# Eight-core convolution block: the third set of W1 in zps at the start, and the second copy of x loaded behind the second couple

## The chip, the cores and the metric

The kernel runs on all eight cores of one Trainium2 chip. Each core takes one image of the batch, and nothing is exchanged between cores. The metric is the device time of the slowest core, in microseconds. The kernel before took 322.55 us in the median of three runs (322.47 to 322.95).

## The reference, cut to what matters

```python
def reference(x, w1, b1, w2, b2, cweight):          # x: (8, 64, 256, 256) float32
    v = group_norm(x, groups=32, eps=1e-5)           # 2 channels in a group, over the whole image
    h = einsum('bchw,oc->bohw', v, w1) + b1          # 64 -> 256 channels
    h = gelu(h)                                      # exact form
    y = einsum('bchw,oc->bohw', h, w2) + b2          # 256 -> 64 channels
    y = patches_4x4(y)                               # per channel, each 4x4 patch
    y = irfft2(rfft2(y) * complex(cweight))          # a fixed 16x16 linear map per channel
    return x + unpatch(y)
```

The statistics of the group norm need the whole image before a single value can be normalised. The last step is a linear map of the 16 positions of a patch, one map per channel, so it is done as a product with a 16x16 matrix.

## The kernel before, in words

**Stages.** A core first loads its image (16.8 MB) into SBUF and takes the statistics while it arrives. Then it normalises, multiplies by W1, applies Gelu, multiplies by W2, transposes, convolves and adds x, all in one pipeline that ends with the stores. The image is kept as 64 chunks of 128 partitions by 512 values (two pixel halves of 64 channels). Two chunks are a couple, so there are 32 couples.

**The load.** SyncE (SP) issues the image in 18 pieces, fifteen of four chunks and then one of two and two of one (`PIECES`), at most four in flight: piece p is issued when piece p-4 has landed (L172). Behind the last piece it issues four transfers of the second copy of x (`load_sums(0)` to `load_sums(3)`, L175), 512 KB each, in another layout called xo. They go into a tile of their own, `sums`, and are the summands of the last addition. After that SP waits for finished additions, stores them and loads further parts of xo (L188 and the lines below it). The wait for xo is in `add_x` of VectorE.

**The statistics.** VectorE (DVE) runs one statistics instruction per chunk (L323) as the pieces land, then a few small ones for the groups (`moments`), GpSimd (POOL) takes the reciprocal root (L214), and DVE normalises the first two couples (L295).

**Warming.** TensorE (PE) issues 7, 7 and 5 products whose result nobody reads (`WARM`, L406): the first 7 behind piece 14, the next 7 behind the last piece, and 5 behind the mean. Each is two matmul records.

**The pipeline on PE.** W1 gives 256 channels, cut in four sets of 64. Unit u is set `u % 4` of couple `u // 4`, 128 units in all. `mm1(u)` is the product with W1 (eight matmul records, L359), `gelu(u)` is one instruction of ScalarE (ACT, L221) that reads the product out of PSUM into `hid`, `mm2(u)` is the product with W2 (eight records, L372) and adds up over the four sets of a couple. PE runs two units ahead (`LAG = 2`): mm1(0), mm1(1), mm1(2), mm2(0), mm1(3), mm2(1), mm1(4), mm2(2) and so on. Its order is the order written, and a wait holds all that stands behind it.

**PSUM.** It has eight banks of 512 float32 values. `hps` holds two products of W1, two banks each; `yps` and `zps` have two banks each. `mm1(u)` writes half `u % 2` of hps and so waits until `gelu(u - 2)` has read it. The sum of W2 goes to yps, except for couples 1 and 3 (`Y_IN_Z`), which use zps; from couple 4 on zps belongs to the convolution (L395). Ahead of the pipeline zps holds the convolution's taps, which ACT reads before the warming begins.

**The rest of a couple.** ACT copies the sum of W2 to SBUF (L231), DVE transposes it chunk by chunk (L302, which counts up `transposed`), and after eight chunks PE convolves (L395, 32 records for one part n, one part behind each couple from couple 4 on). DVE adds part n to xo (`add_x(n)`, L310), five couples behind the first. `convolve(n)` waits for `add_x(n - 1)`, which frees zps. The last four parts are convolved at the end into hps, yps and zps.

Of the kernel before, what the change touches and what calls it, by code (L numbers as in the profile page):

```python
# [10 lines left out]
ACT = mybir.ActivationFunctionType  # L11
# [35 lines left out]
TWO = 2  # L47
# [3 lines left out]
Y_IN_Z = (1, 3)  # L51
KEPT = 4
IN_FLIGHT = 4


def filter_tables():
# [25 lines left out]
def program(nc, x, xo, smalls, out):  # L82
    ctx = ExitStack()
    with ctx:  # L84
# [63 lines left out]
        def channel(b, l, i):  # L148
            return image[i * C:(i + 1) * C, b * BATCH:(b + 1) * BATCH, l * BLK:(l + 1) * BLK]

        def y_of(j):

            return zps[:] if j in Y_IN_Z else yps[:]

        def z_of(n):
# [11 lines left out]
        @block.sync  # L167
        def _(sp):
            def load(piece):
                first, chunks = LOADS[piece]  # L170
                of = slice(first, first + chunks)
                sp.dma_start(image[:, of], x[:, of]).then_inc(x_in[piece % IN_FLIGHT], 16)  # L172

            def load_sums(n):
                sp.dma_start(sum_of(n), xo[:, n]).then_inc(xo_in[n % SUMS], 16)  # L175

            for piece in range(IN_FLIGHT):
                load(piece)
            for piece in range(IN_FLIGHT, len(LOADS)):

                sp.wait_ge(x_in[piece % IN_FLIGHT], 16 * (piece // IN_FLIGHT))
                load(piece)
            for n in range(GROUPS):
                load_sums(n)
            for n in range(LAST):

                sp.wait_ge(z_added, n + 1)
                sp.dma_start(out[:, n], sum_of(n)).then_inc(x_out[n % SUMS], 16)  # L188
                if 1 <= n <= GROUPS:

                    sp.wait_ge(x_out[n - 1], 16)
                    load_sums(n - 1 + GROUPS)
                if n % GROUPS == GROUPS - 1:
                    for m in range(n + GROUPS + 1, min(n + 2 * GROUPS, LAST) + 1):
                        load_sums(m)
            for i in range(NI):

                sp.wait_ge(z_added, LAST + 1 + i)
                sp.dma_start(out[:, LAST, i], sum_of(LAST)[:, i]).then_inc(x_out[LAST % SUMS], 16)
            for k in range(SUMS):  # L200

                sp.wait_ge(x_out[k], 16 * ((LAST + 1) // SUMS + (NI - 1 if k == LAST % SUMS else 0)))
# [13 lines left out]
        @block.scalar  # L216
        def _(act):
            def gelu(u):

                act.wait_ge(mm1_done, u + 1)  # L220
                nc.scalar.activation(hid[:, u % KEPT], hps[:, u % 2], ACT.Gelu,  # L221
                                     bias=b1[:, u % SETS:u % SETS + 1]).then_inc(gelu_done, 1)

            def copy_y(j):

                act.wait_ge(mm2_done, j + 1)
                if j >= 2:

                    act.wait_ge(transposed, TWO * (j - 1))
                if j < COUPLES - 1:  # L230
                    nc.scalar.activation(ysb[:, j % 2], y_of(j), ACT.Identity,  # L231
                                         bias=b2[:, 0:1]).then_inc(ycopied, TWO)
                else:
                    for a in range(TWO):
                        nc.scalar.activation(ysb[:, j % 2, a], yps[:, a], ACT.Identity,  # L235
                                             bias=b2[:, 0:1]).then_inc(ycopied, 1)

            act.dma_start(small[:], smalls).then_inc(small_in, 16)

            act.wait_ge(nhalf_ready, 1)  # L240
            nc.scalar.activation(spare[:], nhalf[:], ACT.Gelu)

            act.wait_ge(small_in, 16)
            act.wait_ge(taps_ready, 1)
            taps = zps[:, 0].rearrange("p (l o) -> p l o", o=POS)
            places = wconv[:].rearrange("p l (a o q) -> p a q l o", a=CH, o=POS)
            for n in range(SEL):
                last = nc.scalar.activation(places[:, n // 2, n % 2], taps, ACT.Copy, scale=sel[:, n:n + 1])  # L248
            last.then_inc(wconv_ready, 1)

            for u in range(LAG):
                gelu(u)
            for u in range(LAG, COUPLES * SETS + LAG):
                if u < COUPLES * SETS:
                    gelu(u)
                j, s = divmod(u - LAG, SETS)
                if s == SETS - 1:
                    copy_y(j)
# [81 lines left out]
        @block.tensor  # L340
        def _(pe):
            T = nc.tensor

            def tiles():

                for i in range(NI):
                    for a in range(TWO):
                        h = i if a == 0 else 1 - i
                        yield a, i, h, slice(i * C, (i + 1) * C), slice(h * C, (h + 1) * C)

            def mm1(u):
                j, s = divmod(u, SETS)
                if s == 0:
                    pe.wait_ge(normed, TWO * (j + 1))
                if u >= 2:

                    pe.wait_ge(gelu_done, u - 1)
                for a, i, _, own, there in tiles():
                    last = T.matmul(hps[there, u % 2, i], w1[own, s * C:(s + 1) * C], image[own, TWO * j + a],  # L359
                                    start=True, stop=True)  # L360
                last.then_inc(mm1_done, 1)

            def mm2(u):
                j, s = divmod(u, SETS)

                pe.wait_ge(gelu_done, u + 1)
                if j > 1 and s == 0:

                    pe.wait_ge(ycopied, TWO * (j if j > Y_IN_Z[-1] + 1 else j - 1))
                y = y_of(j)  # L370
                for a, i, h, own, there in tiles():
                    last = T.matmul(y[own, h], w2[there, s], hid[there, u % KEPT, i],  # L372
                                    start=s == 0, stop=s == SETS - 1)
                if s == SETS - 1:
                    last.then_inc(mm2_done, 1)

            def convolve(n):

                b, g = divmod(n, GROUPS)
                if g == 0:  # L380
                    pe.wait_ge(transposed, BATCH * (b + 1))
                if n == 0:
                    pe.wait_ge(ycopied, TWO * (Y_IN_Z[-1] + 1))
                if 1 <= n < FIRST_LAST:

                    pe.wait_ge(z_added, n)
                if n == LAST:

                    pe.wait_ge(z_added, FIRST_LAST)
                z = z_of(n)  # L390
                for j in range(GROUP):
                    m, h = divmod(j, HALVES)
                    for i in range(NI):
                        l = g * GROUP + j
                        last = T.matmul(z[h * C:(h + 1) * C, i, m * N:(m + 1) * N],  # L395
                                        wconv[i * C:(i + 1) * C, l], channel(b, l, i), start=True, stop=True)
                last.then_inc(z_ready, 1)

            pe.wait_ge(small_in, 16)
            pe.wait_ge(scaled_ready, 1)  # L400
            T.matmul(zps[:, 0], alpha, scaled[:].rearrange("p l o -> p (l o)"),  # L401
                     start=True, stop=True).then_inc(taps_ready, 1)

            def idle(products):
                for _ in range(products):
                    T.matmul(hps[0:C, 0, 0, 0:P], wconv[:, 0], wconv[:, 1:3].rearrange("p l c -> p (l c)"),  # L406
                             start=True, stop=True)

            pe.wait_ge(wconv_ready, 1)
            long_load = PIECES.index(2) - 1  # L410
            pe.wait_ge(x_in[long_load % IN_FLIGHT], 16 * (long_load // IN_FLIGHT + 1))
            idle(WARM[0])

            last_load = len(LOADS) - 1
            pe.wait_ge(x_in[last_load % IN_FLIGHT], 16 * (last_load // IN_FLIGHT + 1))
            idle(WARM[1])

            pe.wait_ge(nmean_ready, 1)
            idle(WARM[2])
            for u in range(LAG):  # L420
                mm1(u)
            for u in range(LAG, COUPLES * SETS + LAG):
                if u < COUPLES * SETS:
                    mm1(u)
                mm2(u - LAG)
                j, s = divmod(u - LAG, SETS)
                n = j - BATCH // TWO
                if s == SETS - 1 and 0 <= n:
                    convolve(n)

            pe.wait_ge(ycopied, CHUNKS)
            for n in range(FIRST_LAST, BATCHES * GROUPS):
                convolve(n)
# [46 lines left out]
```

## Time and profile before

| | us |
|---|---|
| median of three runs | 322.55 |
| lowest and highest run | 322.47, 322.95 |
| the profiled execution's own time | 322.04 |
| its span, slowest core (core 3) | 320.3 |
| spans of the eight cores | 318.3 to 320.3 |
| PE busy | 258.5 (81%) |
| ACT busy | 178.6 (56%) |
| DVE busy | 168.0 (52%) |
| DMA queue of SP | 50.34 MB, 48.8% of 16 engines |

Times in the profile are microseconds from the first instruction of a core. The span is shorter than the time by what lies around it (322.04 less 320.3, 1.74 us). "Busy" counts the time in which an engine runs an instruction; a row of the timeline merges equal instructions (x16 means sixteen of them), gives their start and length, and in brackets the idle time of the engine before them and what ended it. Matmul records are pipelined: the length of a group of them is up to a fifth of a microsecond more than the distance to the next group's start.

### The profile page before, as it was taken

To read this page: it belongs to the slowest core of one execution; us is meant where nothing else is said; L and a number is where in the kernel's file an instruction comes from. 1 tells how busy PE (TensorE), PEld (TensorE's weight loads), DVE (VectorE), ACT (ScalarE), POOL (GpSimd) and SP (SyncE) were. 2 spreads that over 40 slices of the span, in tenths; PEclk is the share of its full clock that TensorE was granted. 3 is DMA by queue.
4 is the path that set the end of the run, shared out by engine and by line. 5 is a ranking of instruction groups with operands and counts; after the bars stand their busy time and mean duration, and the time that the engine had idled before them with its cause. 6 is when DMAs were issued, how large, how long until landed. Compare 5 with 4: busy or idle time off the path is not lost.

```text
span 320.3 us, 6901 instructions; the slowest of 8 cores (318.3 to 320.3 us)
## 1 busy us (share of the span) xinstructions
PE 258.5 (81%) x3112; PEld 122.2 (38%) x3112; DVE 168.0 (52%) x243; ACT 178.6 (56%) x167; POOL 1.9 (1%) x6
## 2 busy tenths in 40 slices
PE   0200002799999999999999999999999999999973
PEld 0000002433334444444444444444444444444453
DVE  0687989803444554444444444444445555555455
ACT  1300000078776667777766777777776677776620
POOL 0100000000000000000000000000000000000000
PEclk9999999999999999999999999999999999999989
DMA  7999999600000144892284129312921481157127
GB/s 182 307 334 340 346 342 311 242 2 0 2 2 0 68 140 134 209 315 112 78 203 198 68 71 261 134 65 87 276 101 65 107 289 68 65 122 277 68 113 282
DMA packets 12125, 51.13 MB, mean 160 GB/s; under 512 B 1344, under 2 KB 1344, under 8 KB 10176
## 3 DMA queue, kind: packets, MB, share of 16 engines
q1 hardware_dynamic: 11952, 50.34, 48.8%
q8 instruction: 24, 0.39, 0.5%
q10 hardware_dynamic: 144, 0.36, 0.4%
q14 instruction: 5, 0.04, 0.0%
HBM read 33.91 MB, written 16.78 MB: 158 GB/s over the span
## 4 chain that ended last, share of the span: by engine, by line
PE 77%; DMA 16%; DVE 3%; issue 1%; ACT 1%; DVEq 0%; SPq 0%; POOLq 0%
PE hps L359 34%; PE yps L372 32%; DMA image<-x 16%; PE zps L395 7%; PE zps L372 2%; DVE stats L323 1%; PE hps L395 1%; DVE image L302 1%; DVE image L310 0%; ACT hid L221 0%; DVE image L295 0%; SPq L172 0%; ACT ysb L235 0%; DVE members L269 0%; POOLq L84 0%
## 5 line engine op out<-in xcount | busy, mean ns | idle before, releaser
L221 ACT ACTIVATE hid<-hps,small 128x1024 f32<-128x1024 f32 x128 | 142.6, 1115 | 116.0 <-PE hps L359 116.0
L359 PE MATMUL hps<-image,small 64*64 64x512 f32 x1024 | 135.5, 589 | 0.8 <-DVE image L295 0.5
L302 DVE STREAM_TRANSPOSE image<-ysb 128x512 f32<-128x512 f32 x64 | 62.5, 1048 | 128.8 <-ACT ysb L231 126.4
L372 PE MATMUL yps<-hid,small 64*64 64x512 f32 x960 | 127.0, 589 | 0.0
L372 PEld LDWEIGHTS yps<-hid,small 64*64 64x64 f32 x960 | 39.7, 133 | 63.5 <-issue 62.8
L359 PEld LDWEIGHTS hps<-image,small 64*64 64x64 f32 x1024 | 42.5, 133 | 52.6 <-issue 50.6
L323 DVE BATCH_NORM_STATS2 stats<-image 128x6 f32<-128x512 f32 x64 | 39.3, 680 | 15.7 <-DMA image<-x 15.7
L406 PE MATMUL hps<-wconv 128*64 128x128 f32 x38 | 6.3, 329 | 42.3 <-DMA image<-x 40.6
L395 PEld LDWEIGHTS zps<-image,wconv 64*64 64x64 f32 x928 | 29.2, 133 | 14.1 <-issue 14.1
L231 ACT ACTIVATE ysb<-yps,small 128x1024 f32<-128x1024 f32 x29 | 32.1, 1107 | 0.1
L395 PE MATMUL zps<-image,wconv 64*64 64x128 f32 x928 | 31.3, 269 | 0.0
L295 DVE TENSOR_SCALAR image<-image,nmean,rstd 128x512 f32<-128x512 f32 x64 | 30.8, 523 | 0.8 <-POOL rstd L214 0.8
L310 DVE TENSOR_TENSOR image<-zps,image 128x1024 f32<-128x1024 f32 x20 | 24.0, 1198 | 0.0
L406 PEld LDWEIGHTS hps<-wconv 128*64 128x64 f32 x38 | 5.4, 169 | 44.5 <-issue 42.1
L401 PE MATMUL zps<-scaled,small 96*128 96x512 f32 x2 | 2.0, 1128 | 11.3 <-POOL scaled L208 11.3
L310 DVE TENSOR_TENSOR sums<-zps,sums 128x1024 f32<-128x1024 f32 x8 | 9.6, 1196 | 0.0
L248 ACT ACTIVATE wconv<-zps,small 128x512 f32<-128x512 f32 x4 | 2.4, 690 | 10.8 <-PE zps L401 10.8
L372 PE MATMUL zps<-hid,small 64*64 64x512 f32 x64 | 8.3, 589 | 0.0
L395 PE MATMUL hps<-image,wconv 64*64 64x128 f32 x64 | 3.6, 411 | 2.0 <-DVE image L302 2.0
L401 PEld LDWEIGHTS zps<-scaled,small 96*128 96x128 f32 x2 | 0.5, 314 | 11.3 <-issue 11.3
L372 PEld LDWEIGHTS zps<-hid,small 64*64 64x64 f32 x64 | 2.4, 133 | 4.4 <-issue 4.4
L395 PEld LDWEIGHTS hps<-image,wconv 64*64 64x64 f32 x64 | 3.2, 212 | 2.2 <-issue 2.2
(29 smaller groups left out, 18.4 us busy)
## 6 DMA issues: line engine op xcount, KB each, us to landing
image<-x SPq DMA_DIRECT2D x15, 1024.0 KB, 12.5
image<-xo SPq DMA_DIRECT2D x24, 512.0 KB, 9.3
out<-image SPq DMA_DIRECT2D x23, 512.0 KB, 3.2
sums<-xo SPq DMA_DIRECT2D x8, 512.0 KB, 8.5
out<-sums SPq DMA_DIRECT2D x8, 512.0 KB, 3.8
image<-x SPq DMA_DIRECT2D x1, 512.0 KB, 11.4
image<-x SPq DMA_DIRECT2D x2, 256.0 KB, 7.9
out<-image SPq DMA_DIRECT2D x2, 256.0 KB, 3.0
```

What stands on the lines that cost most here:

```text
L221: nc.scalar.activation(hid[:, u % KEPT], hps[:, u % 2], ACT.Gelu, bias=b1[:, u % SETS:u % SETS + 1]).then_inc(gelu_done, 1)
L231: nc.scalar.activation(ysb[:, j % 2], y_of(j), ACT.Identity, bias=b2[:, 0:1]).then_inc(ycopied, TWO)
L248: last = nc.scalar.activation(places[:, n // 2, n % 2], taps, ACT.Copy, scale=sel[:, n:n + 1])
L295: V.tensor_scalar(image[:, c], image[:, c], nmean[:], rstd[:], ALU.add, ALU.mult).then_inc(normed, 1)
L302: V.transpose(turned(TWO * j + a), ysb[:, j % 2, a]).then_inc(transposed, 1)
L310: V.tensor_tensor(part, z_of(n), part, ALU.add).then_inc(z_added, 1)
L323: V.bn_stats(stats[:, HALF_CHUNK * c:HALF_CHUNK * (c + 1)], image[:, c])
L359: last = T.matmul(hps[there, u % 2, i], w1[own, s * C:(s + 1) * C], image[own, TWO * j + a], start=True, stop=True)
L372: last = T.matmul(y[own, h], w2[there, s], hid[there, u % KEPT, i], start=s == 0, stop=s == SETS - 1)
L395: last = T.matmul(z[h * C:(h + 1) * C, i, m * N:(m + 1) * N], wconv[i * C:(i + 1) * C, l], channel(b, l, i), start=True, stop=True)
L401: T.matmul(zps[:, 0], alpha, scaled[:].rearrange("p l o -> p (l o)"), start=True, stop=True).then_inc(taps_ready, 1)
L406: T.matmul(hps[0:C, 0, 0, 0:P], wconv[:, 0], wconv[:, 1:3].rearrange("p l c -> p (l c)"), start=True, stop=True)
```

## The change

It has two parts. `h_of(u)` now says where the product of unit u goes: unit 2 (`LAG`) into zps, all others into the halves of hps in turn, with the index shifted by one from unit 3 on. The waits follow: units 0 to 2 wait for no Gelu, units 3 and 4 wait for gelu(0) and gelu(1), and from unit 5 on each waits for the Gelu two units back, as before. And SP waits, between the last piece of the image and the four loads of xo, until four chunks are transposed (`QUIET = 2` couples).

```diff
+QUIET = 2
...
+        def h_of(u):
+
+            return zps[:] if u == LAG else hps[:, (u if u < LAG else u - 1) % 2]
+
...
                 load(piece)
+            sp.wait_ge(transposed, TWO * QUIET)
             for n in range(GROUPS):
                 load_sums(n)
...
                 act.wait_ge(mm1_done, u + 1)
-                nc.scalar.activation(hid[:, u % KEPT], hps[:, u % 2], ACT.Gelu,
+                nc.scalar.activation(hid[:, u % KEPT], h_of(u), ACT.Gelu,
                                      bias=b1[:, u % SETS:u % SETS + 1]).then_inc(gelu_done, 1)
...
-                if u >= 2:
-
-                    pe.wait_ge(gelu_done, u - 1)
+                if u > LAG:
+
+                    pe.wait_ge(gelu_done, u - (2 if u <= 2 * LAG else 1))
+                h = h_of(u)
                 for a, i, _, own, there in tiles():
-                    last = T.matmul(hps[there, u % 2, i], w1[own, s * C:(s + 1) * C], image[own, TWO * j + a],
+                    last = T.matmul(h[there, i], w1[own, s * C:(s + 1) * C], image[own, TWO * j + a],
                                     start=True, stop=True)
```

## Rows read from the trace of the kernel before

**Rows 1.** The page: busy time, and the chain by engine and by line.
```profile
PE 258.5 (81%) x3112; PEld 122.2 (38%) x3112; DVE 168.0 (52%) x243; ACT 178.6 (56%) x167; POOL 1.9 (1%) x6
...
PE 77%; DMA 16%; DVE 3%; issue 1%; ACT 1%; DVEq 0%; SPq 0%; POOLq 0%
```
**Rows 2.** Spans and granted clock of the cores.
```profile
core 3: 320.3 us, clock 0.994
core 4: 319.6 us, clock 0.998
```
**Rows 3.** The chain on core 3, in order of time: start us, us, what.
```profile
41.51 12.27 DMA image<-x
...
61.35 1.01 DVE image L295 x2
...
63.56 1.12 ACT hid L221
...
69.25 0.86 PE yps L372 x8
...
71.83 0.86 PE hps L359 x8
```
**Rows 4.** Timeline of PE, core 3: start us, us, operation [idle before <-releaser].
```profile
60.64 1.30 PE L406 MATMUL hps<-wconv 128*64 128x128 f32 x10 [1.71 <-DVE nmean L291]
62.41 1.95 PE L359 MATMUL hps<-image,small 64*64 64x512 f32 x16 [0.46 <-DVE image L295]
64.73 1.09 PE L359 MATMUL hps<-image,small 64*64 64x512 f32 x8 [0.38 <-ACT hid L221]
65.64 1.04 PE L372 MATMUL yps<-hid,small 64*64 64x512 f32 x8
66.50 1.04 PE L359 MATMUL hps<-image,small 64*64 64x512 f32 x8
```
**Rows 5.** Timeline of ACT, core 3, the first Gelus.
```profile
63.56 2.12 ACT L221 ACTIVATE hid<-hps,small 128x1024 f32<-128x1024 f32 x2 [47.69 <-PE hps L359]
65.89 1.12 ACT L221 ACTIVATE hid<-hps,small 128x1024 f32<-128x1024 f32 x1 [0.20 <-PE hps L359]
```
**Rows 6.** Timelines of SP and DVE, core 3: xo's issues, last statistics, transposes, first addition.
```profile
50.78 2.58 SPq L175 DMA_DIRECT2D sums<-xo  x4
...
53.80 4.85 DVE L323 BATCH_NORM_STATS2 stats<-image 128x6 f32<-128x512 f32 x8 [0.73 <-DMA image<-x]
...
80.05 1.93 DVE L302 STREAM_TRANSPOSE image<-ysb 128x512 f32<-128x512 f32 x2 [4.16 <-ACT ysb L231]
...
102.44 1.20 DVE L310 TENSOR_TENSOR sums<-zps,sums 128x1024 f32<-128x1024 f32 x1
```
**Rows 7.** Issues of xo by their line, core 3.
```profile
DMA to landing us min/median/max: 5.5/9.2/13.4
```
**Rows 8.** Windows, core 3: us, engines busy, PEclk, DMA share, GB/s.
```profile
0.00:53.80 53.80, 2.05 (x2) 0.50 (x2) 36.48 (x66) 3.91 (x6) 1.29 (x5) 1.00 0.96 309
...
53.80:57.20 3.40, 3.23 (x15) 2.86 (x15) 3.40 (x6) 0.00 (x0) 0.00 (x0) 1.00 0.99 301
57.20:63.00 5.80, 3.63 (x32) 2.87 (x36) 4.63 (x15) 0.00 (x0) 0.56 (x1) 1.00 0.73 272
...
130.00:138.00 8.00, 8.00 (x104) 3.70 (x97) 3.91 (x5) 5.72 (x6) 0.00 (x0) 1.00 0.90 212
```
**Rows 9.** Timeline of PE and DVE, core 4, around the warming.
```profile
53.23 3.22 PE L406 MATMUL hps<-wconv 128*64 128x128 f32 x14 [40.14 <-DMA image<-x]
57.35 5.21 PE L406 MATMUL hps<-wconv 128*64 128x128 f32 x24 [0.90 <-DMA image<-x]
...
60.72 2.83 DVE L295 TENSOR_SCALAR image<-image,nmean,rstd 128x512 f32<-128x512 f32 x6 [0.77 <-POOL rstd L214]
62.49 1.95 PE L359 MATMUL hps<-image,small 64*64 64x512 f32 x16
```
**Rows 10.** Timeline of PE, last convolutions: core 3, then core 4.
```profile
309.58 3.60 PE L395 MATMUL hps<-image,wconv 64*64 64x128 f32 x64 [1.95 <-DVE image L302]
...
309.66 1.98 PE L395 MATMUL hps<-image,wconv 64*64 64x128 f32 x64 [1.95 <-DVE image L302]
```
**Rows 11.** Window in core 3's last convolutions.
```profile
310.00:311.00 1.00, 1.00 (x25) 1.00 (x21) 0.48 (x1) 0.00 (x0) 0.00 (x0) 0.50 0.07 16
```

## The prediction

> **What bounds the kernel now.** I read the page's busy times and chain first. PE is the busiest engine and has 77% of the chain, the image's load has 16% [rows 1]. So there are two phases, a load that PE waits for and a pipeline that PE fills, and whatever PE loses between them is paid in full. Then the spans: core 3 is the slowest, core 4 is 0.7 us behind it [rows 2], so a gain counts only if the slow cores have it. Then the chain in order of time [rows 3]: the last long step of the load ends at 53.78, statistics and moments follow, the first couple is normalised from 61.35, and from the first product on the chain is PE with one break, a Gelu of 1.12 us at 63.56. From there to the final drain the chain is PE. In the timeline of PE that break is an idle time of 0.38 us before the third product of W1, ended by ACT [rows 4]. Last I read SP's issues of xo and the rates around them [rows 6, 8], and the tail of two cores [rows 10, 11].
>
> **Part one, unit 2 into zps.** Removed: the wait of mm1(2) for gelu(0). No instruction is added or dropped. The idle time understates what it costs, since the 1.95 us of the sixteen records before it include a drain that the next group would overlap. Counted by starts: mm1(0) starts at 62.41, and a group after an idle engine takes 0.91 to the next start (64.73 to 65.64), a group in a run takes 0.86 (65.64 to 66.50) [rows 4]. So mm1(1) starts at 63.32 and PE could start mm1(2) at 64.18. Before, mm2(0) starts at 65.64. After, it would start at 64.18 + 0.86 = 65.04, if its own wait, gelu(0), has ended. The first two Gelus run from 63.56 for 2.12, the first for 1.12 [rows 3, 5], so gelu(0) ends at 64.68, 0.36 ahead. Gain: 65.64 - 65.04 = 0.60 us.
>
> What is late next? mm1(3) at 65.90 waits for gelu(0), over since 64.68. mm2(1) at 66.76 waits for gelu(1), over at 65.68. gelu(2) can start when ACT is free, 65.72, and ends near 66.84; mm2(2) comes at 68.48. gelu(3) starts when mm1(3) is through, near 67.0, and ends near 68.1; mm2(3) comes at 70.2. None is late. Couple 1's sum goes into zps from mm2(4), near 71.3 after the change, and gelu(2) has read zps by 66.84. From unit 5 on waits and distances are those of before, where PE ran on without idle time: 69.25 to 71.83 is three groups of 0.86 [rows 3]. So PE, and all that hangs on it up to the last store, moves 0.60 us ahead, and the break is the same on core 4, since its ACT and PE do the same work there. If mm2(0) took the wait over instead, the gain would be lost only for a Gelu over 0.36 us longer than measured. I take 0.60; the lower bound of the gain is the idle time, 0.38.
>
> **Part two, xo behind the second couple.** SP is moved past nothing else: the four issues wait, and behind them on SP stands only the wait for the first addition. The fourth transpose ends at 80.05 + 1.93 = 81.98, less 0.60, so 81.4. Four issues take 2.58, the last of them goes out near 84.0, and a load of xo lands at most 13.4 us after its issue [rows 6, 7]: all four by 97.4. The first addition runs at 102.44, so 101.8 after the change, and needs only the first. The cover is over 4 us for the last load and, by the longest landing, 101.8 - 81.4 - 13.4 = 7 us for the one that is needed; without it each microsecond would go into the end, since the second convolution waits for that addition. Does the traffic hurt the pipeline where it now falls? In a window with the DMA engines at 0.90, PE was busy 8.00 of 8.00 us [rows 8]. I cost it at nothing.
>
> What it may give lies in the load. On core 3 xo is issued at 50.78, before the last pieces have landed. But it stands behind them in SP's queue. By 53.80 the core had moved 309 x 53.8 = 16.6 MB [rows 8], less than the 16.8 MB of the image alone, so hardly any of xo was ahead of piece 14, whose landing at 53.78 sets the statistics [rows 3, 6]. On its own core the change frees nothing there. In the next stretch 301 x 3.4 = 1.0 MB moved, half the 2.1 MB of xo was surely still to come [rows 8], and only the last pieces can profit. On core 3 they have time: eight statistics run without a break [rows 6]. On core 4 they have not: its second warming starts only when the last piece lands, at 57.35, and holds PE until 62.49, though couple 0 was normalised at 60.72 + 1.01 = 61.73 [rows 3, 9]. There 0.76 us hang on the last piece.
>
> The trace does not show a load without xo behind it. Bounds: at most DVE's whole wait for piece 14 goes, 0.73 [rows 6], or core 4's 0.76; at least nothing; a loss only by the clock (below). The nearest row is the rate of 301 GB/s in the last pieces, hardly below the mean of 309, which says that xo takes little from them. So I take 0.15, a fifth of the bound.
>
> The Trainium skill (HBM Reference, section Specifications) says that two cores of a pair share one memory, a core alone streaming about 425 GB/s and each of two about 358. By that rule a core whose partner stays quiet moves 1.05 MB of last pieces in 2.5 us instead of 3.5 at 301, an estimate from the page, and the sum would be 0.60 + 0.73. The rows here, 301 with xo around and 309 without, do not yet show such a step.
>
> **The sum.** Profiled execution: 322.04 - 0.60 - 0.15 = 321.29. The median of the runs lies 0.51 above that execution, so 322.55 - 0.75 = 321.8.
>
> **The rivals.**
> First, the pair: early cores' xo slows late cores' pieces, and without it DVE's wait of 0.73 on piece 14 or core 4's 0.76 goes. 322.55 - 0.60 - 0.73 = 321.2. For it: three runs lie 0.4 to 0.9 above the profiled execution, as if a core's last piece were often later than here. Against it: the byte count above.
> Second, less than forecast: only the idle time of 0.38 comes back, and nothing from the load, 322.55 - 0.38 = 322.17; with another core slowest by chance of its tail, up to 322.4. For it: the tail differs by luck. The same 64 records after the same idle 1.95 us take 3.60 on core 3 and 1.98 on core 4 [rows 10], as core 3's granted clock is 0.50 there, its lower level of 1.2 GHz [rows 11]. A maximum over eight cores can hide tenths.
> Third, slower: the clock at the start. If the last piece lands earlier, warming ends earlier and the idle time before the mean grows; if PE's clock then falls as in core 3's tail, the first products run at the lower level, which there cost 3.60 - 1.98 = 1.62. 322.55 - 0.60 + 1.62 = 323.57. It decides once the idle time reaches the tail's 1.95. Against it: core 3 already idles 1.71 there, as its second seven follow the first at once, and its first products still take the 1.95 us that core 4's take [rows 4, 9]; no core can idle longer unless DVE is later. The Trainium skill (TensorE: Matmul & The Clock Gate, section HAM oscillation) has this rule, that idle gaps between bursts bring the clock to half; the tail of core 3 agrees, that of core 4 does not.
> Fourth, the change doesn't do what it says: unit 3 or 4 waits longer in its new half of hps, or xo comes late. Then about 322.55. The times above exclude it by 1.2 us or more at unit 3.
>
> **How the numbers follow.** Forecast 0.49, its own range 321.5 to 322.0. The pair 0.19. Less than forecast 0.20. Slower by the clock 0.07. No effect 0.05. A measurement of this kernel can tell about 0.2%, 0.65 us, from no change, so faster means below 321.90: that is the pair and two thirds of the forecast, 0.19 + 0.33 = 0.52. Slower is 0.07 and a little of the no-effect case, 0.08. Same is the rest, 0.40. The range reaches from just below the pair's time to the end of the second rival: 321.1 to 322.4; the clock's case and half of no effect stay out.
>
> **What would show it.** Part one: PE's row of the first products reads x24 without a break, mm2(0) starts 2.63 us after mm1(0) instead of 3.23, and no wait of PE for ACT is left. Part two: SP issues xo near 81 to 84, the rate from the image's end to there is near zero, and DVE's addition waits for no DMA. DVE's last wait for the image and the start of mm1(0) on the late cores tell forecast and pair apart: the forecast has mm1(0) at 61.9 to 62.4 on the slowest core, the pair some 0.7 earlier. It is wrong if PE shows a new idle time in the first couple, if the first products take longer than 1.95 us for sixteen, or if the slowest core's load ends later than before.

## The result and the profile after

The changed kernel takes 350.72 us (median of 4 runs, 350.46 to 350.93), against 322.55 before. Over the runs taken beside each other the ratio is 1.0872, with a 95% interval of 1.0856 to 1.0888. It is slower by 28.17 us; the prediction said 321.8, in a range of 321.1 to 322.4.

The page of the profile after: its span, busy times, clock in 40 slices, chain, and PE's two costliest groups. They answer to [rows 1] and [rows 2].

```profile
span 349.0 us, 6901 instructions; the slowest of 8 cores (346.8 to 349.0 us)
PE 287.8 (82%) x3112; PEld 123.6 (35%) x3112; DVE 167.8 (48%) x243; ACT 180.2 (52%) x167; POOL 1.9 (1%) x6
PEclk9999999988888888888888888899999999999996
PE 79%; DMA 15%; DVE 3%; issue 1%; DVEq 1%; SPq 0%; ACT 0%; POOLq 0%
...
L365 PE MATMUL hps<-image,small 64*64 64x512 f32 x1016 | 146.2, 648 | 0.5 <-DVE image L300 0.5
L378 PE MATMUL yps<-hid,small 64*64 64x512 f32 x960 | 137.0, 644 | 0.0
```

No wait took the place of the removed one: PE has 79% of the chain, and the 1976 records of the pipeline have 0.5 us of idle time before them in all. What changed stands in the clock's row. From the ninth to the 26th slice it reads 8, and then it returns to 9. PE is not waiting, it is slower.

The timeline of PE after on core 6, the slowest, answers to [rows 4] (columns: start, duration, form and count, idle time before):

```profile
61.09 1.31 PE L412 MATMUL hps<-wconv 128*64 128x128 f32 x10 [1.07 <-DVE nmean L296]
62.86 1.95 PE L365 MATMUL hps<-image,small 64*64 64x512 f32 x16 [0.46 <-DVE image L300]
64.62 1.04 PE L365 MATMUL zps<-image,small 64*64 64x512 f32 x8
65.48 1.04 PE L378 MATMUL yps<-hid,small 64*64 64x512 f32 x8
66.34 1.04 PE L365 MATMUL hps<-image,small 64*64 64x512 f32 x8
67.20 1.16 PE L378 MATMUL yps<-hid,small 64*64 64x512 f32 x8
68.16 1.24 PE L365 MATMUL hps<-image,small 64*64 64x512 f32 x8
69.21 1.25 PE L378 MATMUL yps<-hid,small 64*64 64x512 f32 x8
70.26 1.25 PE L365 MATMUL hps<-image,small 64*64 64x512 f32 x8
```

The schedule is the one foreseen: the third product of W1 follows without idle time, and mm2(0) starts 65.48 - 62.86 = 2.62 us after mm1(0); 2.63 was predicted, and before it was 3.23. Up to 67.20 a group follows the last after 0.86 us. From 68.16 on it takes 1.05, though still nothing stands before it.

Windows of the same core (busy time of PE, PEld, DVE, ACT and POOL with their counts, then granted clock, DMA share, GB/s):

```profile
66.00:67.00 1.00, 1.00 (x16) 0.37 (x12) 0.00 (x0) 1.00 (x2) 0.00 (x0) 1.00 0.00 0
67.00:68.00 1.00, 1.00 (x12) 0.33 (x8) 0.00 (x0) 0.69 (x2) 0.00 (x0) 0.92 0.09 16
68.00:69.00 1.00, 1.00 (x12) 0.35 (x8) 0.00 (x0) 0.56 (x1) 0.00 (x0) 0.81 0.00 0
...
220.00:225.00 5.00, 5.00 (x56) 2.05 (x52) 3.90 (x5) 3.06 (x3) 0.00 (x0) 0.81 0.88 251
225.00:230.00 5.00, 5.00 (x72) 2.22 (x64) 0.00 (x0) 3.12 (x3) 0.00 (x0) 0.91 0.21 83
230.00:235.00 5.00, 5.00 (x52) 1.79 (x48) 3.89 (x5) 3.33 (x4) 0.00 (x0) 1.00 0.21 84
```

The granted clock falls to 0.81 of the upper level of 2.4 GHz, which lies between its two levels, near 67.6 (the window from 67 to 68 has 0.92), some 4.7 us after mm1(0). It returns to 1.00 near 227.5, with PE as busy ahead of that as behind it. That is 160 us, and it accounts for the loss, as an estimate: 160 / 1.05 = 152 groups, each 1.05 - 0.86 = 0.19 longer, make 29.0 us, less the schedule's 0.60 is 28.4. Measured were 28.17. All eight cores do the same: the mean clocks of the whole span lie between 0.904 and 0.909, and the fall comes 3.8 to 4.8 us after each core's first product of W1. The two cores of a pair (0 and 1, 2 and 3, and so on) fall within about 0.2 us of each other, each by its own clock, and are down equally long, 159.9 or 160.2 us; counted from the later core of each pair, the fall comes after 3.8 to 4.1 us.

**A level that comes and goes.** In the runs below, too, cores fall in pairs, and one such pair sets the time of a run. So I count pairs, eight cores giving four in each execution; a pair counts as fallen when its mean clock is below 0.95. The kernel before was run 63 times in all, with medians of 321.50 to 321.64 beside the experiments; 58 runs lie between 320.8 and 323.0. In three others one pair had a mean clock near 0.91, as in the changed kernel (349.8 to 351.0). In the last two both pairs of one die were down, to means of 0.84 to 0.94 (366.7 and 374.3), which may be another event; no trace of it was kept. Ratios leave out the runs in which only some of the pairs had it.

### The profile page after: what moved, and what is told of

Same layout as the page of the kernel before. It is cut to its first block, busy times and chain, and to the rows that moved or that the text cites. A ratio compares the mean times of both kernels' runs of the same rounds, so it can differ in the third digit from the quotient of the medians.

```text
span 349.0 us, 6901 instructions; the slowest of 8 cores (346.8 to 349.0 us)
## 1 busy us (share of the span) xinstructions
PE 287.8 (82%) x3112; PEld 123.6 (35%) x3112; DVE 167.8 (48%) x243; ACT 180.2 (52%) x167; POOL 1.9 (1%) x6
## 4 chain that ended last, share of the span: by engine, by line
PE 79%; DMA 15%; DVE 3%; issue 1%; DVEq 1%; SPq 0%; ACT 0%; POOLq 0%
PE hps L365 35%; PE yps L378 33%; DMA image<-x 15%; PE zps L401 7%; PE zps L378 2%; DVE stats L328 1%; PE hps L401 1%; PE yps L401 0%; DVE image L307 0%; DVE image L300 0%; DVEq L85 0%; PE zps L365 0%; SPq L176 0%; ACT ysb L240 0%; POOLq L85 0%
## 5 line engine op out<-in xcount | busy, mean ns | idle before, releaser
L365 PE MATMUL hps<-image,small 64*64 64x512 f32 x1016 | 146.2, 648 | 0.5 <-DVE image L300 0.5
L378 PE MATMUL yps<-hid,small 64*64 64x512 f32 x960 | 137.0, 644 | 0.0
L365 PEld LDWEIGHTS hps<-image,small 64*64 64x64 f32 x1016 | 41.0, 144 | 63.4 <-issue 62.7
L412 PE MATMUL hps<-wconv 128*64 128x128 f32 x38 | 7.0, 364 | 42.9 <-DMA image<-x 41.8
L401 PEld LDWEIGHTS zps<-image,wconv 64*64 64x64 f32 x928 | 30.4, 143 | 17.3 <-issue 17.3
L401 PE MATMUL zps<-image,wconv 64*64 64x128 f32 x928 | 33.1, 284 | 0.0
L412 PEld LDWEIGHTS hps<-wconv 128*64 128x64 f32 x38 | 6.4, 194 | 44.7 <-issue 43.3
L378 PE MATMUL zps<-hid,small 64*64 64x512 f32 x64 | 10.0, 696 | 0.0
L401 PE MATMUL hps<-image,wconv 64*64 64x128 f32 x64 | 2.9, 347 | 2.0 <-DVE image L307 2.0
```

The lines of the kernel that those rows point to most:

```text
L365: last = T.matmul(h[there, i], w1[own, s * C:(s + 1) * C], image[own, TWO * j + a], start=True, stop=True)
```

## The experiments

**The two parts apart.** The first kernel is the changed one without SP's wait:

```diff
-            sp.wait_ge(transposed, TWO * QUIET)
```

> Part one alone: unit 2 goes into zps, xo is issued behind the last piece as before. Theory A (the break does it): the short break of PE behind the first two products of W1 is what kept the granted clock up on the cores; without it the clock falls to 0.81 some 4 us after the first product and stays there for 160 us, whatever SP does. Then about 350.7 us, granted clock near 0.91 over the span on most cores. Theory B (the load does it): the clock falls because no DMA traffic stands ahead of and beside the first products. Then the clock stays at 0.99 and the kernel takes 322.55 less 0.60, about 321.9. Theory C (both are needed): about 321.9 here too, told from B by the run with part two alone.

The second is the kernel before with that line alone.

> Part two alone: xo waits for the second couple's transposes, unit 2 stays in hps and waits for the first Gelu. Theory A: the break is still there, the clock stays near 0.99, and the time is that of before, 322.55 less at most 0.15. Theory B: the clock falls to 0.81 for 160 us, 29 us more, near 351.3. Theory C: no fall, 322.4 to 322.6.

Part one alone: 349.70 us, ratio 1.0876 (95% interval 1.0859 to 1.0892), and 19 of 20 pairs of cores fell. Part two alone: 321.40, ratio 0.9995 (0.9986 to 1.0005), none of 40 fell. So the loss is all of part one. The one pair that was spared stands in the profiled execution of the first (spans and mean clocks of the cores):

```profile
core 0: 318.8 us, clock 0.990
core 1: 317.9 us, clock 0.994
core 2: 347.2 us, clock 0.912
core 3: 347.1 us, clock 0.912
```

One kernel in one execution: two cores end 29 us ahead of their neighbours, and both belong to one pair. Nothing that the program orders differs between the pairs, so no wait and no place in a bank makes the loss by itself.

**The break put back.** Both parts stay, zps still takes unit 2, and only the pause returns, in mm1:

```diff
+                if u == LAG:
+                    pe.wait_ge(gelu_done, 1)
```

> Both parts, but PE waits for the first Gelu ahead of unit 2 as it did before, though unit 2 writes zps: the break is back, the bank and the late xo stay. Theory A and C: no fall of the clock, 322.4 to 322.6. Theory B: the clock falls as in the changed kernel, near 351.3 us. A fall here with none in the run with part two alone would point at the banks themselves.

Measured: 321.33, ratio 0.9991 (0.998 to 1.0001). Of 40 pairs 4 fell, both pairs of one die in two of ten runs (367.41 and 365.71, means of 0.86 to 0.94), as in two runs of the kernel before. None fell as in the changed kernel. The timeline of PE on core 5 of this run has the break again:

```profile
61.12 1.95 PE L367 MATMUL hps<-image,small 64*64 64x512 f32 x16 [0.47 <-DVE image L300]
63.45 1.09 PE L367 MATMUL zps<-image,small 64*64 64x512 f32 x8 [0.38 <-ACT hid L226]
```

The banks and the shifted waits of the units behind are free of blame: with the 0.38 us that PE stands still, the clock stays up.

**The break filled.** The kernel before, with four more products of W1 (half a unit, not used by anything) ahead of its third unit:

```diff
+            for a, i, _, own, there in list(tiles())[0:2]:
+                T.matmul(zps[there, i], w1[own, 0:C], image[own, a], start=True, stop=True)
```

> The kernel before with its break filled: between the second and the third product of W1, PE runs four more matmul records (two tiles of set 0, 0.43 us) into zps, whose result nobody reads. Banks, waits, xo and all starts stay as before, so without the clock the time stays at about 321.6. Theory A1 (it is PE's unbroken run as such): the clock falls to 0.81 in most executions, near 350 us on the cores hit. Theory D (the shifted halves of hps, or the whole pipeline 0.6 us ahead of ACT and DVE, do it): no fall, 321.6.

Measured: 349.76 us; 6 of 16 pairs fell. PE of core 2, one of the cores hit:

```profile
61.16 1.95 PE L359 MATMUL hps<-image,small 64*64 64x512 f32 x16 [0.46 <-DVE image L295]
62.93 1.02 PE L423 MATMUL zps<-image,small 64*64 64x512 f32 x4
63.50 1.31 PE L359 MATMUL hps<-image,small 64*64 64x512 f32 x8
66.29 1.52 PE L372 MATMUL yps<-hid,small 64*64 64x512 f32 x8
```

Here the order of the units, the banks and the waits are those of before, and work in the place of the pause is enough to bring the low clock, if less often than without any pause (15 of 16 pairs after). The place is filled thinly: from 62.93 to 63.50 four records start, where an unbroken run starts eight in 0.86 us. That may be why fewer pairs fell; it was not tried with more.

**Where the break stands.** Once a group later, behind unit 2, by a longer wait of mm2(0); and once a group earlier, between units 0 and 1:

```diff
-                pe.wait_ge(gelu_done, u + 1)
+                pe.wait_ge(gelu_done, 2 if u == 0 else u + 1)
```

> The changed kernel, but the first product of W2 waits for the second Gelu, which should hold PE some 0.6 us after three products instead of two. Theory A2 (any break in the first microseconds will do): no fall of the clock, about 321.6, the gain of 0.6 spent again. Theory A3 (the break must come before the third group, so that the first stretch stays under 2 us): the clock falls, near 350. Theory D: falls, near 350.

```diff
+                if u == 1:
+                    pe.wait_ge(normed, 5)
```

> The changed kernel with a break of some 0.45 us one group earlier: the second product of W1 waits until five chunks are normalised. Then PE runs unbroken. Theory A2: no fall, near 321.5. Theory A3 (the first stretch short, what follows may be long): no fall as well. Theory E (PE must stand still while ACT takes up its first Gelu beside DVE): this break ends just as the first Gelu starts, so the clock falls, near 350. Theory D: near 350.

Later: 349.85, 5 of 8 pairs fell. Earlier: 321.31, ratio 1.0002 (0.9988 to 1.0015), none of 32. PE of core 0 of the later one:

```profile
61.22 1.95 PE L365 MATMUL hps<-image,small 64*64 64x512 f32 x16 [0.46 <-DVE image L300]
62.99 1.04 PE L365 MATMUL zps<-image,small 64*64 64x512 f32 x8
64.55 1.17 PE L378 MATMUL yps<-hid,small 64*64 64x512 f32 x8 [0.52 <-ACT hid L226]
65.53 1.25 PE L365 MATMUL hps<-image,small 64*64 64x512 f32 x8
```

And of core 6 of the earlier one:

```profile
61.74 1.09 PE L367 MATMUL hps<-image,small 64*64 64x512 f32 x8 [0.46 <-DVE image L300]
63.11 1.09 PE L367 MATMUL hps<-image,small 64*64 64x512 f32 x8 [0.28 <-DVE image L300]
64.02 1.04 PE L367 MATMUL zps<-image,small 64*64 64x512 f32 x8
64.88 1.04 PE L380 MATMUL yps<-hid,small 64*64 64x512 f32 x8
```

The later break, 0.52 us idle, did not keep the clock up. The earlier one did, though its idle time is only 0.28 and twenty-four records and more follow it without a break. Counted by starts, against the 0.91 of a first group, it is 63.11 - 61.74 - 0.91 = 0.46 long; by the same count the break of before is 64.73 - 62.41 - 1.77 = 0.55, as two groups without a break take 1.77.

**How short a break may be.** Unit 2 waits for the sixth normalised chunk, which is ready just behind its turn:

```diff
+                if u == LAG:
+                    pe.wait_ge(normed, 6)
```

> The changed kernel with a very short break in the place of the old one: the third product of W1 waits until six chunks are normalised, which should end about 0.1 us behind the point where PE would come to it. If any stop of PE in that place protects, the clock stays and the kernel takes about 321.1. If the break must have a length, as the one of 0.4 us has, the clock falls: near 350.

Measured: 349.98, ratio 1.0882 (1.0861 to 1.0902), 8 of 8 pairs. From mm1(0) to the third group 1.83 us went by, instead of 1.77. So this bubble was 0.06 by starts, and did not keep the clock up; sizes between it and the 0.46 of the earlier break were not tried.

**What PE did ahead.** No third warming, so that PE stands idle before the first product, and a longer one:

```diff
-WARM = (7, 7, 5)
+WARM = (7, 7, 0)
```

> The changed kernel without the third warming (0 instead of 5 products), so PE is idle for some 3.4 us ahead of its first product. Theory F (what counts is the step from idle to full work): if the granted clock is at its lower level when the products start, the step is taken in two and the clock does not fall to 0.81: some 322 to 323 us, 1 to 2 of it the slow start. Theory A: the run is unbroken all the same and the clock falls: near 351.

```diff
-WARM = (7, 7, 5)
+WARM = (7, 11, 7)
```

> The changed kernel with longer warming: 11 and 7 products instead of 7 and 5, so that PE's idle times ahead of the first product of W1 go or shrink. Theory F (the step from idle to full work does it): no fall, about 321 to 322 by how far the warming overruns. Theory L (the length of the dense run itself): the clock falls, near 350, perhaps earlier.

The cold start: 322.94, ratio 1.004 (1.002 to 1.0059), 1 of 28 pairs fell. In its profiled execution five cores are at 0.50, the lower level of 1.2 GHz, for some of the first 6 us, at least one of them in each pair. That fits the 1.4 us by which the time lies above that of before beside it (322.94 - 321.58). Cores 1, 2 and 6 run the unbroken sequence at 1.00 beside such a neighbour and do not fall. The longer warming: 349.28, ratio 1.086 (1.0819 to 1.0901), 8 of 8 pairs. With a slow start the clock was spared nearly as with a break; a longer run-up did not spare it.

**The neighbour.** On the odd cores POOL holds a mark back by four products of its own, and DVE and PE wait for the mark instead of the last piece. The even cores do not compute them; a flag that each core loads tells which it is.

```diff
+LATE = (0, 1) * 4
...
+            with nc.gpsimd.If(behind > 0):
+                for n in range(4):
+                    nc.gpsimd.tensor_tensor(lost[n][:], cw.unsqueeze(2).broadcast_to([CH * FREQS, CL, POS]),
+                                            beta.unsqueeze(1).broadcast_to([CH * FREQS, CL, POS]), ALU.mult)
+            nc.gpsimd.memset(mark[:], 0.0).then_inc(go, 1)
...
+                if piece == len(LOADS) - 1:
+                    dve.wait_ge(go, 1)
...
-            pe.wait_ge(x_in[last_load % IN_FLIGHT], 16 * (last_load // IN_FLIGHT + 1))
+            pe.wait_ge(go, 1)
```

> The changed kernel with its odd cores late: GpSimd reads a flag that differs from core to core and, where it is set, runs four extra products ahead of letting DVE and PE take the last piece of the image; PE's second and third warming move with it. An odd core then starts its first product some 3.5 to 4.5 us behind where it would, and from there runs unbroken like its neighbour. In the traces so far a pair of cores (0 and 1, 2 and 3, ...) has its clock at 0.81 together or not at all, and where the two started over about a microsecond apart it was mostly spared. Theory G (two neighbours that start their unbroken runs together do it): with the pairs pulled apart no clock falls, the late cores end 3.5 to 4.5 us behind: 324.5 to 326. Theory H (each core's unbroken run alone, or the whole chip's): the clock falls on most cores, 350 to 354.

The control has all eight cores late by the same, `LATE = (1, 1) * 4`.

> The control for the run with late odd cores: the same kernel, but the flag is set on all cores, so every core has the extra wait and the later warming, and neighbours start together again. Theory G and H: the clock falls as in the changed kernel, 352 to 355. If it doesn't fall here, the extra wait or the later warming protects by itself, and the run with late odd cores tells nothing of pairs.

Staggered: 324.8 and 352.1, and 1 of 8 pairs fell. All late: 354.76, ratio 1.103 (1.1009 to 1.1051), 8 of 8 pairs. Cores 0 and 1 of the staggered kernel, first the spans, then PE of core 0, then of core 1:

```profile
core 0: 317.3 us, clock 0.991
core 1: 321.6 us, clock 0.986
```

```profile
60.67 1.95 PE L385 MATMUL hps<-image,small 64*64 64x512 f32 x16 [0.46 <-DVE image L317]
63.30 1.04 PE L398 MATMUL yps<-hid,small 64*64 64x512 f32 x8
```

```profile
65.21 1.95 PE L385 MATMUL hps<-image,small 64*64 64x512 f32 x16 [0.18 <-DVE image L317]
66.98 1.04 PE L385 MATMUL zps<-image,small 64*64 64x512 f32 x8
67.83 1.04 PE L398 MATMUL yps<-hid,small 64*64 64x512 f32 x8
```

Both cores run the unbroken sequence (63.30 - 60.67 = 2.63 and 67.83 - 65.21 = 2.62), one 4.5 us behind the other by their own clocks, and neither falls. The control has the same added work and falls. So the unbroken sequence of one core is not enough; the low clock hangs on cores starting it together. Of the four pairs in this execution, 0 and 1 as well as 4 and 5 show it cleanly, as cores 3 and 7 run part of their first group at 0.50 (1.21 and 1.25 us instead of 0.91). The delay also halves the number of cores of a die and of the chip that start together, which this run can't tell from the neighbour. For the neighbour speak the single pairs that fell, or were spared, alone. The offsets at the start agree as far as they go; the cores of a pair can be compared by their own clocks, as in every kept trace the two of a fallen pair fall within about 0.2 us of each other. In the part-one kernel the spared pair starts 1.36 apart and the hit ones 0.51, 1.26 and 1.16; with the later break it is 1.81 and 0.99 against 0.04 and 0.36. But in the control a pair 1.56 apart fell, so no limit can be read from them.

**Other engines, and the data.** DVE holds back the second and third couple, so that it does not work beside PE's first groups:

```diff
+                if j == 1:
+                    dve.wait_ge(mm1_done, 3)
...
+                    if j == 0:
+                        dve.wait_ge(mm1_done, 6)
```

> The changed kernel with DVE held back: it normalises the second couple behind the third product of W1 and the third couple behind the sixth, so that it is idle beside PE's first 2.7 us. PE's run stays unbroken up to the fifth product. Theory K (PE and DVE busy together at the start do it): no fall of the clock, 321.55 less 0.6, about 321.0, a little more if the fifth product waits. Theory L (PE's runs alone): the clock falls, near 350.

And the changed kernel with zeros for the image and both weights:

```diff
+    w1t = np.zeros((C, HID), np.float32)
+        np.concatenate([np.zeros((HID, C), np.float32).reshape(SETS, C, C).transpose(1, 0, 2).reshape(C, SETS * C)] * NI),
+    maps = [{"x": np.zeros((P, CHUNKS, CW), np.float32), "xo": np.ascontiguousarray(onto[b]), "smalls": smalls} for b in range(B)]
```

> The changed kernel with zeros in x (the copy that is normalised), W1 and W2, all instructions and waits the same; the output is not the reference's. If the values count, as they would for a limit on current, the clock stays at 0.99 and the time is the 321.0 that the changed schedule would have at full clock. If it is the engines' activity as counted by instructions, the clock falls as before, near 350. The Trainium skill (TensorE: Matmul & The Clock Gate, section Seeing it yourself) says of a peak-current limit that all-zero operands don't trip it, so by the page no fall.

DVE held back: 349.21, ratio 1.0871 (1.082 to 1.0922), 11 of 12 pairs, with the idle time of DVE in its place on core 0:

```profile
63.52 1.00 DVE L300 TENSOR_SCALAR image<-image,nmean,rstd 128x512 f32<-128x512 f32 x2 [2.93 <-PE zps L369]
```

Zeros: 320.67, ratio 0.9975 (0.9964 to 0.9987), none of 32 pairs. Core 3's PE does the same unbroken sequence, and at the full clock it goes on at 0.86:

```profile
62.49 1.95 PE L365 MATMUL hps<-image,small 64*64 64x512 f32 x16 [0.46 <-DVE image L300]
64.25 1.04 PE L365 MATMUL zps<-image,small 64*64 64x512 f32 x8
65.11 1.04 PE L378 MATMUL yps<-hid,small 64*64 64x512 f32 x8
...
66.83 1.04 PE L378 MATMUL yps<-hid,small 64*64 64x512 f32 x8
```

The instructions and their order are those of the changed kernel, the values are not, and the loss is gone. So the level answers to the values that are multiplied, and not to how busy PE is alone. The Trainium skill (TensorE: Matmul & The Clock Gate, section Seeing it yourself) tells of a limiter of peak current that takes a die to 13/16 of the clock within about 5 to 20 us of a third core beginning dense products, for as long as the load lasts, and that operands of all zero or one do not set it off. The level of 0.81 and the zeros agree, and the 3.8 to 4.8 us are near its lower end. The rest differs here: it takes single pairs, 0 and 1 staying at 1.00 while 2 and 3 of the same die are down; it ends after 160 us with the load going on; and all eight cores ran the same dense products without such a fall in 58 of 63 runs before.

**Another way to the gain.** To have the gain of the start without the unbroken run, mm1(0) of the kernel before takes its chunks one by one, as they are normalised, and the break stays:

```diff
+                    for a in range(TWO):
+                        pe.wait_ge(normed, a + 1)
+                        for i in range(NI):
+                            h = i if a == 0 else 1 - i
+                            last = T.matmul(hps[h * C:(h + 1) * C, 0, i], w1[i * C:(i + 1) * C, 0:C],
+                                            image[i * C:(i + 1) * C, a], start=True, stop=True)
```

> The kernel before, with its first product of W1 in the order of the chunks: the four records of chunk 0 as soon as that is normalised, the four of chunk 1 behind the next. PE starts about 0.48 us sooner and stops briefly between the halves; the first Gelu and all behind it come 0.43 us sooner, and the break ahead of the third product stays. Theory A3 (a first stretch under 2 us, then a break, protects): no fall, 321.55 less 0.43, about 321.1, a ratio of 0.9987. If the clock falls, the break protects only because of what stands before it.

Measured: 321.72, ratio 1.0 (0.9988 to 1.0012), 2 of 48 pairs. PE does start 0.49 us earlier on the slowest core (61.92 against 62.41), but the first product takes longer in this order, and the first Gelu starts at 63.50 against 63.56. From the third warming's start to mm2(0) it is 4.97 us on the slowest core, where before it was 5.00. No version tried is faster than the kernel before by more than its measurement can tell.

## Why the prediction was wrong

**Part one's schedule was right.** 0.60 us were to go, mm2(0) was to come 2.63 us after mm1(0), and nothing was to be late next. The distance is 2.62, and PE on core 6 has no wait for ACT. (The sequence of the prediction has mm2(4) near 71.9, not 71.3; nothing hangs on it.) With zeros, where the clock stays up, the whole kernel is faster by 321.5 - 320.67 = 0.83 (against the runs of before beside it; by the interval of the ratio 0.4 to 1.2). That fits part one's 0.60 and the 0.75 of the sum. The signs named for part one came as forecast, and none of them watched the clock of the later groups.

**The step that failed** is the sentence that from unit 5 on waits and distances are those of before. Waits are, distances are not: 1.05 instead of 0.86. It took 69.25 to 71.83, three groups of 0.86, from [rows 3] as the price of a group anywhere, but that price held only at the granted clock of 1.00 that PE had there. The prediction priced the break at the time in which PE stood still and did not ask what else stood on it.

**The rival that was missing.** The only slower case considered a longer idle time and the lower level, at 1.62 us and a chance of 0.07. Here less idle time brought another level, and it stayed for 160 us. As a rival this would have read: all eight cores run the products without a break from their start; if the clock goes to 0.81, each of the remaining groups takes 0.86 / 0.81 = 1.06, 0.20 longer, and the kernel loses that for each of them while it holds. The Trainium skill's limiter, above, is such a rule; the rows of before, at 1.00 with all eight cores busy, spoke against it, and it was not weighed. The chance could not have been read from the profile, where the same products ran at 1.00 for 240 us; but a price of many times the gain of 0.6 should have been set against it.

**Part two.** Its cost of nothing was right: SP issues the four loads behind the fourth transpose, at 84.23 instead of the 81 to 84 of the forecast, as the low clock has delayed that by then, and DVE's addition, as in [rows 6], waits for no DMA. The rows are SP's and DVE's on core 6 after:

```profile
84.23 2.74 SPq L179 DMA_DIRECT2D sums<-xo  x4
```

```profile
109.26 1.19 DVE L315 TENSOR_TENSOR sums<-zps,sums 128x1024 f32<-128x1024 f32 x1
```

Its gain was not seen in the time: 0.15 was taken, and alone it gives a ratio of 0.9995 with an interval across 1, 0.0005 x 321.56 = 0.16 us, with bounds of -0.16 and 0.45. The rival of the pair, 0.73 earlier on the late cores, is outside that. The load does show it, in its last piece. With xo behind the image, PE stands idle for the last piece ahead of its second seven products on 28 of 32 cores (before, part one alone, the filled break and the first product by chunks), on core 4 before for 0.90 us [rows 9]. With xo held back it does on 1 of 8 cores after and 1 of 8 with part two alone, where core 4's row has both sevens in one:

```profile
52.48 6.26 PE L408 MATMUL hps<-wconv 128*64 128x128 f32 x28 [40.40 <-DMA image<-x]
```

So the loads of xo did hold up the last piece, more than the rates of the prediction (301 against 309 GB/s) let it expect, but on most cores the first product hangs on the statistics of piece 14. mm1(0) starts at 60.63 to 62.12 on the eight cores with part two alone, against 60.66 to 62.49 before. The Trainium skill's rule that the two cores of a pair share one memory (HBM Reference, Specifications) would allow such a delay too; these runs do not tell a core's own xo from its neighbour's.

One sign of being wrong came. After, mm1(0) starts at 61.60 to 63.32, 62.86 on the slowest core, where the forecast had 61.9 to 62.4, and that core's last statistics begin at 54.26, against 53.80 [rows 6]. With part two alone the latest core begins them at 53.52, so this is more likely scatter between executions than a cost of part two; it explains at most 62.86 - 62.41 = 0.45 of the 28 us.

**What stays open.** The runs show that the fall is the rule only with the unbroken start, with cores that start it together, and with real data; they do not show why. A limit on the rise of the current of two neighbours would fit all three, but nothing here measures a current. Nor is it known why the kernel before, after its break, runs 240 us as densely without a fall, or why 5 of its 63 runs had one; nor from which length a break protects, between 0.06 and 0.46 us by starts; nor what ACT's first Gelus add, which were not moved by themselves.

## What to carry to other kernels

Price a removed stall at more than the stall: where it lies between an idle phase and a long dense one, ask whether the granted clock behind it will be the same, and give that its own price over the whole dense stretch. When a kernel gets slower by some per cent and no engine waits more, read the mean clock of each core first, and the distance of equal groups in the timeline next. A run in which two neighbouring cores differ from the rest, in one kernel, says that the order of the work and its waits do not decide alone.

## What was not expected of the hardware

The clock granted to PE has a level of 0.81 beside 1.00 and 0.50. In the changed kernel it falls on both cores of a pair together, 3.8 to 4.8 us after they begin dense products side by side, and stays for 160 us. A pause of 0.38 us after the second group, or 0.28 after the first, changed 15 of 16 pairs into 4 of 40 (none of the four as in the changed kernel) and 0 of 32; one of 0.52 us a group later left 5 of 8. A start some 4.5 us apart left 1 of 8. With zeros it was 0 of 32.
